# Half a spectrum, shared products, ScalarE normalisation and folded scores in the first two stages of an audio tower

**Trace summary.** How to read it: one execution, slowest core, us unless ns; L and a number is a source line. 1 busy time by engine, 2 the same in 40 slices (tenths; PEclk the granted TensorE clock), 3 DMA queues, 4 the chain that set the end, 5 groups by cost and what they waited for, 6 DMA issues and landing times. The chain is left out here.

```text
span 724.4 us, 13548 instructions
## 1 busy us (share of the span) xinstructions
PE 639.8 (88%) x4269; PEld 550.3 (76%) x4278; DVE 497.2 (69%) x1263; ACT 390.9 (54%) x1068; POOL 238.2 (33%) x443
## 2 busy tenths in 40 slices
PE   2888799978988887999999999999999999999544
PEld 2666589967767676899998898898789888998422
DVE  7999556667877775233358134566878689968995
ACT  3554356657867777344353322725582658485643
POOL 0487834647876776144320010001110110101111
PEclk9999989989999999999999999999999999999965
DMA  8500112110010000310000000000000000000000
GB/s 326 211 1 1 29 32 38 31 22 16 15 22 14 14 14 2 77 49 1 1 1 1 0 1 1 1 0 1 1 1 0 23 1 1 2 1 23 1 22 23
DMA packets 30502, 18.51 MB, mean 26 GB/s; under 512 B 23854, under 2 KB 28526, under 8 KB 30062
## 3 DMA queue, kind: packets, MB, share of 16 engines
q1 hardware_dynamic: 30446, 17.80, 8.5%
HBM read 16.22 MB, written 1.57 MB: 25 GB/s over the span
## 5 line engine op out<-in xcount | busy, mean ns | idle before, releaser
L570 PE MATMUL PS<-WD,G 128*128 128x192 f32 x960 | 165.2, 327 | 0.0
L570 PE MATMUL PS<-X,WU 128*128 128x512 f32 (+1 forms) x720 | 153.5, 365 | 3.4 <-ACT G L1119 1.4
L570 PEld LDWEIGHTS PS<-WD,G 128*128 128x128 f32 x960 | 155.6, 190 | 1.0
L1119 ACT ACTIVATE G<-PS,cols 128x512 f32<-128x512 f32 (+1 forms) x144 | 88.2, 616 | 113.7 <-PE PS L570 112.1
L570 PEld LDWEIGHTS PS<-X,WU 128*128 128x128 f32 x720 | 120.2, 188 | 28.1 <-ACT G L1119 4.1
L1089 ACT ACTIVATE E<-PS,nmC 128x128 f32<-128x128 f32 x192 | 66.9, 382 | 4.4 <-DVE nmC L1519 4.4
L2099 POOL TENSOR_TENSOR E<-E,rdC 128x512 f32<-128x512 f32 x48 | 49.7, 1050 | 31.7 <-DVE rdC L1536 24.3
L2184 POOL TENSOR_SCALAR rsF<-rsF 128x1 f32<-128x1 f32 x16 | 4.1, 254 | 144.4 <-ACT q2F L1244 144.4
L1299 DVE SCALAR_TENSOR_TENSOR cv<-x,cols,cv 128x512 f32<-128x512 f32 x80 | 45.5, 641 | 4.2 <-ACT cv L1007 4.2
L1299 DVE SCALAR_TENSOR_TENSOR H<-PS,comb,H 128x192 f32<-128x192 f32 x64 | 23.7, 409 | 31.9 <-PE PS L570 31.5
L1089 ACT ACTIVATION_READ_ACCUMULATOR E<-PS,nmC 128x1 f32 x192 | 43.1, 224 | 0.0
(11 more groups left out here) (263 smaller groups left out, 1378.1 us busy)
## 6 DMA issues: line engine op xcount, KB each, us to landing
raw<-in_w_ffn SPq DMA_DIRECT2D x32, 120.0 KB, 2.6
WD<-in_w_ffn SPq DMA_DIRECT2D x1, 2880.0 KB, 15.3
x<-in_x0b SPq DMA_DIRECT2D x1, 1572.0 KB, 7.1
rows<-in_rows SPq DMA_DIRECT2D x1, 1314.0 KB, 10.9
out<-H SPq DMA_DIRECT2D x3, 384.0 KB, 2.6
MIX<-in_w_in SPq DMA_DIRECT2D x1, 1024.0 KB, 5.3
x<-in_x1b SPq DMA_DIRECT2D x1, 786.0 KB, 8.4
x<-in_x0a SPq DMA_DIRECT2D x1, 524.0 KB, 3.7
```

The lines of the kernel that those rows point to most:

```text
L570: return nc.tensor.matmul(o, l, r, start=start, stop=stop, **kw)
L1119: act.activation(q["G"][:, m, 0:size * T], up_bank(m)[:, 0:size * T], ACT.Gelu, bias=cols[:, HB + w * HCH + m:HB + w * HCH + m + 1]).then_ ...
```

**Old kernel.**

| what | value |
|---|---|
| median of 3 runs | 725.82 us |
| profiled execution, its own time | 726.14 us |
| span in the profile | 724.4 us |
| TensorE products busy | 639.8 us (88%) |
| VectorE busy | 497.2 us (69%) |
| ScalarE busy | 390.9 us (54%) |
| GpSimd busy | 238.2 us (33%) |
| mean granted TensorE clock | 0.966 of full speed |

**Computes.**

```python
# first stage (token mixer): B=16 sequences, S=256 steps, C=192 channels
h = depthwise_conv(x, w_dw, taps=7) + b_dw
h = einsum('od,bds->bos', w_pw, h) + b_pw
h = max_pool(relu(h), 2)                       # 128 steps are left
y = real(fft2(h))                              # over 128 steps and 192 channels
h = (y - mean(y)) * rsqrt(var(y) + 1e-5) * gamma + beta
# second stage: one-head attention on the normalised h, added to h
Q, K, V = z @ Wq.T + bq, z @ Wk.T + bk, z @ Wv.T + bv
h = h + softmax(Q @ K.T / sqrt(192)) @ V
# third stage: attention with 12 heads of 16 channels; then a dense FFN, four experts with gates,
# a recurrent attention and a quantised FFN
```

**Patch.** In the first stage the transform over channels keeps 97 of 192 frequencies; the transform over time reads the other 95 mirrored, with a third matrix of minus the sine, for both sequences of a pair at once. The pointwise product's last 64 output rows of both sequences come out of one product of 128 rows. The normalisation moves from VectorE to ScalarE, as a scale and a bias; GpSimd makes the bias. In the second stage the weights of Q and K are multiplied together once at the start (the biases ride on a row of ones), so that the scores need one projected tile and the normalised tile itself. In the third stage the first reciprocal of VectorE is put elsewhere in the step's order. The order of the loads changes with it.

```diff
@@ loads
+            load(ident[:, :], "ident", "in_fold")
+            for j, (n, b) in enumerate((("wq", "bq"), ("wk", "bk"))):
+                sp.dma_start(natural[:, j, 0, :], d[n][:, 0, :]).then_inc(s["in_fold"], 16)
+                for r in (slice(0, 64), slice(65, 128)):
+                    sp.dma_start(natural[r, j, 1, :], d[n][r, 1, :]).then_inc(s["in_fold"], 16)
+                bias = d["cols"].rearrange("p n -> n p")[COL[b]:COL[b] + 2]
...
             load(A["x0"][:, 2:8], "x0b", "in_x")
             load(A["x1"][:, 2:8], "x1b", "in_x")
-            load(A["fd"][:, :, :], "fd", "in_dft")
-            load(A["fs"][:, :, :], "fs", "in_dft")
...
@@ TensorE
             def a_pointwise(u):
+                cv0, cv1, w = a["cv0"][u.slot], a["cv1"][u.slot], a["wpw"]
+                full, rest = PS[:, 2 * u.slot, :], PS[:, 2 * u.slot + 1, 0:S]
                 after(pe, "last_tap", u, per=2)
+                after(pe, "pooled", u, back=2, per=2, k=1)
+                mm(full, w[:, 0, 0:128], cv0[:, :, :], True, False)
                 for p in range(2):
-                    bank = PS[:, 2 * u.slot + p, :]
-                    after(pe, "pooled", u, back=2, per=2, k=p + 1)
-                    for m in range(2):
-                        o, k = bank[:, m * S:m * S + S], slice(m * 128, m * 128 + 128)
-                        mm(o, a["wpw"][:, 0, k], a["cv0"][u.slot][:, p, :], True, False)
-                        last = mm(o, a["wpw"][:, 1 + p, k], a["cv1"][u.slot][:, :], False, True)
-                    last.then_inc(s["pointwise"], 1)
+                    last = mm(full[:, p * S:(p + 1) * S], w[:, 1 + p, 0:128], cv1[:, :], False, p == 1)
+                last.then_inc(s["pointwise"], 1)
+                after(pe, "pooled", u, back=2, per=2, k=2)
+                mm(rest, w[:, 0, 192:320], cv0[:, 0, :], True, False)
+                mm(rest, w[:, 0, 128:256], cv0[:, 1, :], False, False)
+                mm(rest, w[:, 1, 192:320], cv1[:, :], False, True).then_inc(s["pointwise"], 1)
 
             def a_dft_c(u):
...
-                    mm(PS[:, 4 + p, 0:2 * C], h[:, 0, :], a["fd"][:, 0, :], True, False)
-                    mm(PS[:, 4 + p, 0:2 * C], h[:, 1, :], a["fd"][:, 1, :], False, True)\
-                        .then_inc(s["dft_c"], 1)
+                    mm(o, h0[:, p, :], a["fd"][:, 0, :, :], True, False)
+                    mm(o, h1[:, 0, :], a["fd"][:, 1 + p, :, :], False, True).then_inc(s["dft_c"], 1)
+
+            def turn_weights():
+
+                pe.wait_ge(s["in_fold"], 16 * 11)
...
             def a_dft_t(u):
...
+                mm(low, cos, a["Z"][:, :, 0, up], True, False)
+                mm(low, sin, a["Z"][:, :, 1, up], False, True)
+                mm(high, cos, a["Z"][:, :, 0, down], True, False)
+                mm(high, minus_sin, a["Z"][:, :, 1, down], False, True).then_inc(s["dft_t"], 1)
...
@@ TensorE, second stage: queries and keys, scores
-                for m in range(3):
+                for m in range(2):
                     o, k = PS[:, 1, m * T:(m + 1) * T], slice(m * 128, m * 128 + 128)
...
-                q, k = m_["qT"][u.slot], m_["kT"][u.slot]
+                q, k = m_["qT"][u.slot], m_["zT"][u.slot]
...
@@ ScalarE
+            def a_norm(u):
                 for p in range(2):
                     i = 2 * u.slot + p
...
+                    after(act, "a_nb", u, per=2, k=p + 1)
+                    after(act, "h_A", u, back=2, per=2, k=p + 1)
+                    act.activation(a["yn"][i][:, :], PS[:, 6 + u.slot, p * C:(p + 1) * C], ACT.Identity,
+                                   bias=a["rs"][i][:, 0:1], scale=a["rs"][i][:, 1:2]).then_inc(s["y_normed"], 1)
...
@@ VectorE
             def a_pool(u):
...
+                i = 2 * u.slot
+                for k, width in ((0, 2 * S), (1, S)):
+                    after(dve, "pointwise", u, per=2, k=k + 1)
+                    after(dve, "relu", u, back=2, per=2, k=k + 1)
+                    dve.tensor_reduce(a["hp"][i + k][:, 0:2 - k, :].rearrange("p s t -> p (s t)"),
+                                      PS[:, i + k, 0:width].rearrange("p (t two) -> p t two", two=2), AX.X, ALU.max)\
+                        .then_inc(s["pooled"], 1)
...
-            def a_norm(u):
-                for p in range(2):
-                    i = 2 * u.slot + p
-                    after(dve, "a_rstd", u, per=2, k=p + 1)
-                    after(dve, "h_A", u, back=2, per=2, k=p + 1)
-                    dve.tensor_scalar(a["yn"][i][:, :], PS[:, 6 + p, 0:C], a["mv"][i][:, 0:1], a["rs"][i][:, 1:2],
-                                      ALU.subtract, ALU.mult).then_inc(s["y_normed"], 1)
...
@@ VectorE, third stage
             pipelined(dve, B, 2, 3, [(from_second(c_norm_x, 2), 1), (from_second(c_stats, 2), 0), (from_second(c_norm, 2), 1),
-                                     (from_second(c_aggr, 2), 0), (c_cT, 4), (c_add, 5), (only(B - 1, first_x), 4),
+                                     (from_second(c_aggr, 2), 0), (c_recip_first, 3), (c_cT, 4), (c_add, 5), (only(B - 1, first_x), 4),
                                      (c_rowmax_first, 2), (c_recip_second, 3), (c_rowmax_second, 2), (from_second(c_q), 1),
-                                     (c_pT2, 3), (from_second(c_k), 1), (c_recip_first, 2), (c_v, 2)])
+                                     (c_pT2, 3), (from_second(c_k), 1), (c_v, 2)])
@@ GpSimd
+                for p in range(2):
+                    i = 2 * u.slot + p
+                    after(pool, "a_rstd", u, per=2, k=p + 1, nop=True)
+                    pool.tensor_scalar(a["rs"][i][:, 0:1], a["mv"][i][:, 0:1], a["rs"][i][:, 1:2], minus1[:, 0:1],
+                                       ALU.mult, ALU.mult).then_inc(s["a_nb"], 1)
```

More of the change, by code:

```diff
@@ L50 @@
     NROW += _w
-RETIRED = ["b_" + n for n in ("st mv rs_a rstd normed turned zT qk_made qk v_made v scored rowmax max exp p_turned pT "
+RETIRED = ["dft_c", "relu", "a_st", "a_mv", "a_rstd", "y_normed", "a_gamma", "z_copied"] + ["b_" + n for n in ("st mv rs_a rstd normed turned zT qk_made qk v_made v scored rowmax max exp p_turned pT "
                               "recip attended added").split()] + \
@@ L325, in audio_tower @@
         hT = [sb(f"hT{i}", [128, 2, T]) for i in range(4)]
-        Z = [sb(f"Z{i}", [128, 2 * C]) for i in range(2)]
+        Z = sb("Z", [128, 2, 2, C // 2 + 1])
         A = dict(lt0=lt0, lt1=lt1, x0=x0, x1=x1, wpw=wpw, fd=fd, fs=fs, cv0=cv0, cv1=cv1, hp=hp, hT=hT, Z=Z, yn=yn, st=st, mv=mv, rs=rs)
@@ L487, in _ @@
             load(A["x1"][:, 0:2], "x1a", "in_x0")
-            sp.dma_start(A["wpw"][:, 0, 0:C], d["wpw"][:, 0, :]).then_inc(s["in_pw"], 16)
-            for p in range(2):
-                r = slice(64 * p, 64 * p + 64)
-                sp.dma_start(A["wpw"][r, 1 + p, 0:C], d["wpw"][r, 1, :]).then_inc(s["in_pw"], 16)
+            for r, k, at, c0, c1 in ((slice(0, 128), 0, 0, 0, 128), (slice(0, 64), 1, 0, 0, 128), (slice(64, 128), 2, 0, 0, 128),
+                                     (slice(0, 128), 0, 192, 128, C), (slice(0, 64), 1, 192, 128, C),
+                                     (slice(64, 128), 1, 256, 128, C)):
+                sp.dma_start(A["wpw"][r, k, at:at + c1 - c0], d["wpw"][r, k and 1, c0:c1]).then_inc(s["in_pw"], 16)
@@ L492, in _ @@
             load(A["x0"][:, 2:8], "x0b", "in_x")
             load(A["x1"][:, 2:8], "x1b", "in_x")
-            load(A["fd"][:, :, :], "fd", "in_dft")
-            load(A["fs"][:, :, :], "fs", "in_dft")
+            half_spectrum = d["fd"].rearrange("p k (h c) -> p k h c", h=2)[:, :, :, 0:C // 2 + 1]
+            for r, k in ((slice(0, 128), 0), (slice(0, 64), 1), (slice(64, 128), 2)):
+                sp.dma_start(A["fd"][r, k, :, :], half_spectrum[r, k and 1, :, :]).then_inc(s["in_dft"], 16)
@@ L496, in _ @@
+            sp.dma_start(A["fs"][:, 0:2, :], d["fs"]).then_inc(s["in_dft"], 16)
             load(rows[:, :], "rows", "in_A")
[L497 to L502, removed]
+            sp.dma_start(Bm["wv"][:, 0, :], d["wv"][:, 0, :]).then_inc(s["in_B"], 16)
@@ L504, in _ @@
+            for r in (slice(0, 64), slice(65, 128)):
+                sp.dma_start(Bm["wv"][r, 1, :], d["wv"][r, 1, :]).then_inc(s["in_B"], 16)
+            sp.dma_start(Bm["wv"][64:65, 1, :], d["rows"][0:1, ROW["bv"][0]:ROW["bv"][1]]).then_inc(s["in_B"], 16)
             w_ffn = d["w_ffn"].rearrange("p (f n) -> p f n", f=NF)
@@ L591, in a_dft_c @@
+                after(pe, "relu", u, per=2)
                 for p in range(2):
[L592 to L593 removed]
+                    o = PS[:, 4 + p, 0:C + 2]
                     after(pe, "z_copied", u, back=1, per=2, k=p + 1)
[L595 to L597 removed]
@@ L599, in a_dft_t @@
-            def a_dft_t(u):
[L600 to L608, removed]
@@ L609, in _ @@
-            pipelined(pe, B // 2, 2, 2, [(a_dft_c, 3), (a_pointwise, 2), (a_dft_t, 3)])
+                    mm(o, h0[:, p, :], a["fd"][:, 0, :, :], True, False)
```

(88 more changed lines are left out.)

51 lines of the change are left out of this document (28 added, 23 removed).

**Outcome.** New time over old: 0.9846, so faster.

The changed kernel takes 715.33 us (median of 4 runs, 714.57 to 717.41) against 726.15 us for the kernel before in the same session: a ratio of 0.9846 (95% interval 0.9812 to 0.9880), about 11.2 us less. The profiled execution has a span of 713.3 us, 11.1 less than before, so the two traces can be laid side by side.

A forecast was written before the change was run, and what follows sets the result against it. The prediction took VectorE, then GpSimd, to bound the first stage and TensorE the second. From 725.8 us it took 8 (first stage), 7 (second) and 2 (third), and added 2 (start): about 711 us, 703 to 718 in 8 cases of 10.

The forecast's parts named there:

- The step that failed there: Third stage: moving VectorE's first reciprocal later puts GpSimd's scaling behind it and may free VectorE earlier; 2 us saved, uncertain.
- a later scaling feeds the transposes later: Third stage: the moved reciprocal delays the scaling and so the transposes' input; no separate size given.
- pairs of 7.2 us: First stage: pairs fall from about 7.8 to 8.4 us to about 7.2, saving 8 us in eight pairs.
- The failed term: First stage: GpSimd gains two one-column operations, up to 438 ns each, going from about 6.4 to 7.2 us a pair.
- the 1.4 of the forecast: First stage: TensorE's frequency products, 17.1 us for six pairs, halve, saving 1.4 us a pair.
- Two us were allowed for: Start: transposes and fold wait for eleven more loads ahead of the main input; 2 us added.
- This step: Second stage: the folded weight removes four TensorE instructions, 0.5 us for each of about 14 steady sequences, 7 us.
- The slower outcome named: First stage: TensorE loses full clock, roughly 6 us a pair become nearly 12; with late weights about 745 us; slower 4%.

**Why the prediction was right in its time and wrong in its steps.**

The forecast was 711 us with a range of 703 to 718, faster with 94%; 715.33 us was measured. The direction and the range held, but the sum behind them did not: a first stage that was to win 8 us less 2 us at its start lost 7.8 us, the second won 8.2 us where 7 were forecast, a reordered instruction in the third stage that was to win 2 us won 8.6 us in the trace, and 2.0 us came in stages that nobody touched. The errors, of 13.8 us one way and 9.8 us the other, mostly cancelled. That the time fell into the range was luck.

**The main cause.** The gain is the move of one VectorE reciprocal in the third stage behind the next sequence's normalisations. Put alone into the kernel before, it took 718.20 against 728.53 us, a ratio of 0.9858, where the whole change has 0.9846; with only this move undone, the changed kernel took 725.53 us, 0.9953 of the time before. GpSimd scales the exponentials as soon as it has the reciprocal. Before, that scaling (two operations of about 1.05 us in a row) ran beside two normalisations of VectorE from SBUF to SBUF, which took 0.74 and 0.83 us on average between 170 and 240 us of the trace (nine and eight of them); with the move they take 0.39 and 0.30 us. The normalised tile heads the chain of the step (TensorE turns it, ScalarE reads it), and the mean period fell from 8.38 to 7.69 us over thirteen steps, from 8.54 to 7.67 us over five late ones. Nearly all of it is the first normalisation: where it got ahead of the scaling and took 0.37 to 0.38 us, in four of the thirteen steps before, the period was 7.72 to 7.88 us already; where it took 0.74 to 1.27 us, it was 8.16 to 8.85 us. Held back on GpSimd alone, with VectorE's order as before, the scaling gave the short normalisations too and a period of 8.00 us over five late steps, 722.39 us in all, 0.9907 of the time before. So the end of the contention alone gives 0.54 of the 0.87 us. The rest goes with the reciprocal's old place: in the shorter step it waits 0.27 us for ScalarE ahead of the normalisations. That is read from the trace, as is a further 0.23 us in every second late step for which it names no releaser.

**The step that failed there.** The forecast named the two operations that meet, a normalisation of 0.97 us beside the scaling, but sized what their meeting costs at 2 us without a row for the normalisation alone. The trace before had both kinds of step: 0.38 us at 182.47 us in a period of 7.79 us, and 0.97 us at 248.80 in one of 8.64. Nine long steps, most of them nearly one microsecond longer, were there to be read. ScalarE's idle time before it read the turned tile was 2.4 to 2.6 us in most long steps and 1.5 to 1.7 in the short ones; with the move it is 1.0 to 1.1 in all but the first and the last. The forecast also held that a later scaling feeds the transposes later. It does, but TensorE's waits for it came to only some 3 us in nine steps, and the period fell all the same.

**The first stage.** Eight us were to be won there since VectorE was the limit and lost 1.4 us of work a pair, with pairs of 7.2 us to come. That work did go: a pair's pooling is 1.0 us instead of 1.4 and the 0.85 us of normalisation are off VectorE. But 50.5 us from the third pair's taps to the last became 50.1. The failed term was GpSimd's: I put it at 7.2 us a pair, and from 47.12 to 56.02 us, one pair, its instructions add up to 8.5 us. Its load before had been read per pair of 7.8 us, where the timeline had 8.9, and its new operation took 660 ns on average, not at most 438. And its work is not free for VectorE, which the forecast left out. VectorE's ten taps of a pair, each with two tiles in SBUF as inputs, take 5.4 to 5.6 us where none of GpSimd's products of 192 columns (gamma and beta) runs beside them, in the first pairs of both traces; the changed kernel's pairs stood 7.6 and 7.9 us apart there. Before, two of the four products of a pair ran beside the taps, which took 6.0 us. Since ScalarE normalises later, all four do (from 49.26 to 52.54 us, for instance), the taps took 6.7 to 7.3 us, and the pairs stood 8.9 to 9.5 us apart. TensorE's transform over channels fell from 2.85 to 1.86 us a pair, by 1.0 and not by the 1.4 of the forecast, but it did not set the pace. With the normalisation put back on VectorE, and GpSimd's bias operations gone with it, two products ran beside the taps again, these took 6.08 us, and the kernel took 712.27 us, 0.9778 of the time before, about 5 us below the whole change. The pairs were still 9.1 us apart; most of the gain is at the end of the stage, where pairs are no longer hidden: square roots, biases, ScalarE's normalisation and gamma and beta made a chain of 5.1 us a pair (GpSimd's square roots of the last two pairs begin at 86.61 and 91.72 us), where it had been 4.1 us. Moving work to engines that are less busy on average lengthened the chain that the next stage waits for.

A smaller loss was overlooked. ScalarE's first product of a pair stands behind the relu in the new order, and the relu waits for VectorE's pooling; in most pairs VectorE then waits about 0.49 us for that product. No run undid this order alone, so its size is read from the trace only.

**The start.** Two us were allowed for, 4.2 us were seen: the third pair's taps began at 23.98 instead of 19.80 us. About 1.8 us of it is ScalarE's copy of the folded weight and the negated sine, which stood ahead of its product of that pair (22.16 us with these moved behind it). Another 1.7 us went when the pair's input was loaded ahead of the eleven loads for the fold and TensorE turned the weights behind its first pointwise product instead of ahead of it (20.44 us). Which of these two it was stays open; in the trace with the copies moved the last wait was for TensorE's product, not for the input. With the copies moved the kernel took 715.42 us, which can't be told from the changed kernel; with all of it moved it took 719.01 (714.45 to 722.77), and in the trace VectorE then waited 5.2 us for TensorE at the second pair.

**The second stage.** This step came out as forecast, by the traces; no run undid it alone: four TensorE instructions fewer a sequence, on an engine that was full, were to save 7 us. The tiles stand 2.8 us apart instead of 3.39 and the stage is 8.2 us shorter (50.3 to 50.5 us in all five traces with the folded weight, 58.7 before).

**The slower outcome named** was TensorE losing its full clock in the first stage. The clock did fall: the granted share there was 0.83 between 30 and 40 us, 0.81 and 0.85 between 50 and 70 and 0.83 between 70 and 80, where it had been 1.00 throughout, and a pair's pointwise product took 4.71 us instead of 3.28 while it was down. It did not set the stage's pace: between 60 and 70 us TensorE was 9.81 us busy of 10, but VectorE waited for it only once, for 0.53 us, in place of its usual wait for ScalarE. In the run with the normalisation put back the granted share was still 0.83 to 0.95 in four of the five stretches from 30 to 80 us, while the tile behind the stage stood 5.2 us earlier. No run held the clock up, so a small share of the loss may be its own.

**What to carry to other kernels.**

Where two engines slow each other, look at what releases the second one: delaying a signal until the other engine's short, critical operations are done can be worth more than all the arithmetic removed elsewhere, and the trace before can price it: find steps in which the two engines missed each other, compare the period with that of the steps in which they met, and count both kinds. The stretched operation alone misleads: here one stretched by 0.5 us went with 0.1 us a step, and another stretched by 0.4 to 0.9 us with 0.5 to 1.2 us. Before moving work to the engine with the lowest share, count its load per step of that stage from the timeline, and follow the serial chain of the last steps, which no overlap hides. When a change bundles many edits, place common events of both traces side by side first: here they showed at once that two stages cancelled and a third held the gain.

**What the runs showed of the hardware.**

A tensor-scalar operation of VectorE from SBUF to SBUF (192 columns, f32) took 0.30 to 0.41 us alone and 0.82 to 1.27 us beside GpSimd's scaling (0.74 in one case beside another of its products). In the timeline before, it does not seem to run at a lower rate but ends with the other engine's operation: one begins at 248.80 and ends at 249.77, where the first of two scalings that begin at 248.62 and take 2.05 us together ends near 249.65; the next ends at 250.78, the second scaling at 250.67. One that takes 1.27 us, from 239.79, ends at 241.06, 0.12 us behind a scaling that began at 239.90; the seven long ones from 205 us on all end 0.11 to 0.12 us behind the first scaling. VectorE's statistics of the same columns took 0.35 us in both kernels. The Trainium skill, page "SBUF — State Buffer", section "SBUF: two separate sides", says that the port pair which VectorE and GpSimd share "is an **exclusive lock**, not a bandwidth split", taken for the whole instruction by whichever starts first; on VectorE's side it names operations in a mode that uses two ports, and operations with two SBUF inputs where GpSimd's reads SBUF. The trace agrees for the normalisations, by the ends just given. Which of the two got ahead can't be told from the recorded starts alone: normalisations at 205.86 and 223.27 us both begin 0.11 us ahead of the scaling, and the first took 1.27 us and the second 0.37, and beside the second the two scalings took 2.17 us together instead of 2.05. The same sentence counts a VectorE operation with two SBUF inputs as a user of the pair against a GpSimd operation that reads SBUF; the taps are of that kind, and their 6.7 to 7.3 us for ten with four of GpSimd's 192-column products beside them, 6.0 to 6.1 us with two and 5.4 to 5.6 us with none agree. What counts is what runs beside the taps and not GpSimd's busy share: in the trace after, the ten taps from 31.54 us took 5.39 us beside one-column operations alone, and it was these that were slowed.

GpSimd's bias operation on one column took 0.33 us each with VectorE idle (0.66 us for two, at 93.44 us in the trace after) and 1.40 us each at 33.12 us, while VectorE ran its taps. An operation of one element a partition is not cheap there when it has to wait for the other engine.
